# Projecting V with stationary weights in an attention kernel, and filling the output sums by DMA

## The diff under test

V of 126 of the 128 batch-and-head units is projected with the weights of one head stationary and 512 tokens moving, 12 matmuls of 512 columns where there were 24 of 256. It then has the head's columns on the partitions. VectorE turns its 32x32 blocks out of PSUM, SyncE's queue stores the result to DRAM and loads it back in four pieces, and ScalarE and VectorE split it one unit later than before, from SBUF. The first two half batches keep the old form. The output sums are filled with the out bias by DMAs that GpSimd issues, eight at the start and one behind each finished tile of the first three groups; the first addition then reads the sum like all others, and `bO_all` goes.

```diff
+    v_rows = nc.dram_tensor("v_rows", [P, SEQ], F32).ap()
+        v_raw = sb("v_raw", [QB, TT, B])
...
 # SyncE
+            def turn_v(n, k):
+                u = held(sp, n * 4 + k)
+                wait_apart(sp, v_turned, u)
+                sp.dma_start(v_rows, v_raw[:].rearrange("p a t c -> p (a t c)")).then_inc(v_stored, 16)
+                wait_apart(sp, v_stored, u * 16)
+                for q in range(QB):
+                    rows = v_rows.rearrange("(a k) (b c) -> k a b c", a=QB, b=QB)[:, :, q, :]
+                    sp.dma_start(v_raw[q * B:(q + 1) * B].rearrange("p a t c -> p (a t c)"), rows).then_inc(v_loaded, 16)
...
                 for k in range(4):
+                    if not (early and n == 0 and k == 0 or last and k == 3):
+                        turn_v(n, k)
                     if not (last and k == 3):
                         turn(n, k)
...
 # TensorE
+            def project_v_turned(b, h):
+                for kt in range(KT):
+                    tokens = slice(b * SEQ, (b + 1) * SEQ)
+                    last = product(q_ps[:], wv_hi[:, kt, h, :], wv_lo[:, kt, h, :],
+                                   xT_hi[:, kt, tokens], xT_lo[:, kt, tokens], kt == 0, kt == KT - 1)
+                last.then_inc(v_made, 1)
...
-                        pe.wait_ge(v_lo_done, 1 if first and k == 0 else n * 4 + 2 + k)
+                        if first and k == 0:
+                            pe.wait_ge(v_lo_done, 1)
+                        else:
+                            pe.wait_ge(v_turned, u)
                         project_qk(0, nh, nb)
...
-                        project_v(1 if k < 2 else 0, h)
+                        project_v_turned(1 if k < 2 else 0, h)
...
 # ScalarE, behind the split of z
+            def split_turned_v(n, k):
+                u, b, h = n * 4 + k, 0 if k in (0, 3) else 1, (k + 1) % 2
+                act.wait_ge(v_loaded, u * (16 * QB))
+                nc.scalar.activation(v_last[:, b, h * E:(h + 1) * E].rearrange("p (a c) -> p a c", a=QB), v_raw[:, :, TT - 1, :], ACT.Copy)
+                nc.scalar.activation(v_hi[:, b, :, h * E:(h + 1) * E].rearrange("p t (a c) -> p t a c", a=QB),
+                                     v_raw[:].rearrange("p a t c -> p t a c"), ACT.Copy).then_inc(v_hi_done, 1)
...
-                    if not (last and k >= 2):
-                        split_v(1 if k < 2 else 0, h, n * 4 + 3 + k)
...
 # GpSimd
+            def fill_sums(tile):
+                pool.dma_start(acc[:, tile, :], bass.AP(b_O.tensor, b_O.offset, [[0, P], [1, D]])).then_inc(acc_filled[tile], 16)
+
+            for tile in range(GT):
+                fill_sums(tile)
...
                     pool.dma_start(out_rows[:, ds(nth, 1), :].rearrange("p t d -> p (t d)"), xres[:, slot, :]).then_inc(out_stored[slot], 16)
+                    fill_sums(tile)
...
 # VectorE
+            def turn_v(n, k):
+                u = n * 4 + k
+                dve.wait_ge(v_made, u + 3)
+                if not (isinstance(n, int) and n == 0 and k == 0):
+                    dve.wait_ge(v_lo_done, u + 2)
+                nc.vector.transpose(v_raw[:].rearrange("p q t c -> p t q c"),
+                                    q_ps[:].rearrange("p (t q c) -> p t q c", q=QB, c=B)).then_inc(v_turned, 1)
+
+            def rest_turned_v(n, k):
+                u, b, h = n * 4 + k, 0 if k in (0, 3) else 1, (k + 1) % 2
+                dve.wait_ge(v_hi_done, u + 2)
+                hi, lo = (v[:, b, :, h * E:(h + 1) * E].rearrange("p t (a c) -> p t a c", a=QB) for v in (v_hi, v_lo))
+                nc.vector.tensor_tensor(lo, v_raw[:].rearrange("p a t c -> p t a c"), hi.bitcast(F32), ALU.subtract).then_inc(v_lo_done, 1)
...
-                if group == 0:
-                    dve.wait_ge(bcast_loaded, 32)
-                elif group is not None:
-                    dve.wait_ge(final_step, group * GT - GT + tile + 1)
-                before = acc[:, tile, :] if group is None else bO_all[:]
-                nc.vector.tensor_tensor(acc[:, tile, :], o_ps[tile % 2][:], before, ALU.add).then_inc(acc_done, 1)
+                if group is not None:
+                    dve.wait_ge(acc_filled[tile], group * 16 + 16)
+                nc.vector.tensor_tensor(acc[:, tile, :], o_ps[tile % 2][:], acc[:, tile, :], ALU.add).then_inc(acc_done, 1)
...
+                    if not (begin or last and k == 3):
+                        rest_turned_v(n, k)
...
-                        rest_v(1 if k < 2 else 0, h, n * 4 + 3 + k)
+                        turn_v(n, k)
```

More of the change, by code:

```diff
@@ L124, in attention_gated_ffn @@
         half_y, tanh_y = (t[:].rearrange("p k c -> p (k c)") for t in (quant_v, quant_m))
-        bO_all, half_bias = sb("bO_all", [D]), sb("half_bias", [D])
+        half_bias = sb("half_bias", [D])
         mask = sb("mask", [SEQ])
@@ L174, in attention_gated_ffn @@
         v_made, v_hi_done, v_lo_done = sem("v_made"), sem("v_hi_done"), sem("v_lo_done")
+        v_turned, v_stored, v_loaded = sem("v_turned"), sem("v_stored"), sem("v_loaded")
+        acc_filled = [sem(f"acc_filled{t}") for t in range(GT)]
         scores_made = sem("scores_made")
@@ L320, in _ @@
             load_chunk(1)
-            for row, every in ((b_O, bO_all), (ffn_b, half_bias)):
-                sp.dma_start(every[:], bass.AP(row.tensor, row.offset, [[0, P], [1, D]])).then_inc(bcast_loaded, 16)
+            sp.dma_start(half_bias[:], bass.AP(ffn_b.tensor, ffn_b.offset, [[0, P], [1, D]])).then_inc(bcast_loaded, 16)
             sp.wait_ge(wv_lo_done, 1)
@@ L516, in pair @@
                     if not (first and k == 0):
-                        owner, pb, ph = (n, (k - 1) // 2, (k - 1) % 2) if k > 0 else (n - 1, 1, 1)
-                        weigh_v(u - 1, pb, ph, owner * 4 + 2 * pb + 2)
+                        pb, ph = ((k - 1) // 2, (k - 1) % 2) if k > 0 else (1, 1)
+                        weigh_v(u - 1, pb, ph, 2 if first and k < 3 else u)
                     if next_group is not None and h == 1:
@@ L555, in _ @@
                 project_last_out(t, 0)
-            weigh_v(4 * n - 1, 1, 1, (n - 1) * 4 + 4)
+            weigh_v(4 * n - 1, 1, 1, 4 * n)
             for t in range(TT):
@@ L688, in pair @@
                             split_x(b, t, next_group * GT + b * TT + t + 1)
+                    if not (begin or last and k == 3):
+                        split_turned_v(n, k)
                     if early and n == FFN_PAIR - 1 and k == 3:
@@ L703, in pair @@
                     if k == 1 and not last:
+                        act.wait_ge(v_made, n * 4 + 4)
                         split_wv(n + 1)
@@ L950, in scales @@
                 link(nc.vector.tensor_scalar(half_scale[:], scale_xw[:, 0:1], scale_xw[:, 1:2], 0.5, ALU.mult, ALU.mult))
-                dve.wait_ge(bcast_loaded, 32)
+                dve.wait_ge(bcast_loaded, 16)
                 nc.vector.tensor_scalar(half_bias[:], half_bias[:], 0.5, None, ALU.mult)
```

## The program it belongs to

```
xn = layernorm(x)                                  # x: (8, 512, 512)
q, k, v = xn@W_Q + b_Q, xn@W_K + b_K, xn@W_V + b_V # 16 heads, each 512 -> 128
attn = softmax(causal(q k^T / sqrt(128)))
s = (attn v) summed over heads through W_O + b_O
g = silu(dequant(fp8(xn)) @ dequant(fp8(ffn_weight))^T + ffn_bias)
out = x + s * g
```

## Where the time went without the edit

| | |
|---|---|
| median of the timed runs | 1978.41 us |
| profiled execution: its own time, span | 1977.02 us, 1974.4 us |
| granted TensorE clock | 0.998 |
| TensorE matmuls busy | 1950.1 us (99% of the span) |
| VectorE, ScalarE, GpSimd busy | 1448.7, 1286.2, 420.3 us |
| the chain that ended last | TensorE 95%, VectorE 3%, ScalarE 1%, issue 1%, DMA 1% |
| longest wait of TensorE's matmuls, in total | 5.2 us (three waits for `pT_lo` on VectorE) |
| SyncE's queue waiting for VectorE's turned probabilities | 1137.2 us in 127 waits |
| 16 DMA engines, hardware queue | 45.2% of the span |

### Profiler output for the unedited kernel

The page is one execution under the profiler, slowest core; times in us unless marked ns, Lnnn a source line. Parts: engine busy times, 40 slices in busy tenths (PEclk is TensorE's granted clock), DMA queues, the critical chain, the costliest instruction groups (busy, mean ns, idle before and its releaser), DMA issues.

```text
span 1974.4 us, 34607 instructions
## 1 busy us (share of the span) xinstructions
PE 1950.1 (99%) x10824; PEld 1696.9 (86%) x10824; DVE 1448.7 (73%) x3398; ACT 1286.2 (65%) x2976; POOL 420.3 (21%) x245
## 2 busy tenths in 40 slices
PE   8999999999999999999999999999999999999997
PEld 7888888888888888888888888888888888888886
DVE  6888877777776767766877667677687776676776
ACT  4777756666666666666666666666666666666664
POOL 1111112211531111122251121111235112211113
PEclk9999999999999999999999999999999999999999
DMA  6655354443754344444465543444447444434432
GB/s 187 179 138 164 102 179 136 111 113 102 237 163 123 106 120 126 122 135 121 118 213 153 136 123 101 122 128 122 136 125 214 129 137 134 124 101 120 130 102 96
DMA packets 215214, 267.86 MB, mean 136 GB/s; under 512 B 14496, under 2 KB 177872, under 8 KB 215120
## 3 DMA queue, kind: packets, MB, share of 16 engines
q1 hardware_dynamic: 210960, 253.05, 45.2%
q0 software_dynamic: 4160, 13.63, 2.1%
HBM read 175.01 MB, written 91.62 MB: 135 GB/s over the span
## 4 chain that ended last, share of the span: by engine, by line
PE 95%; DVE 3%; ACT 1%; issue 1%; DMA 1%; SPq 0%; DVEq 0%; POOL 0%; ACTq 0%
PE q_ps L351 12%; PE q_ps L353 12%; PE q_ps L352 12%; PE o_ps L353 6%; PE o_ps L351 6%; PE k_ps L351 6%; PE k_ps L352 6%; PE k_ps L353 6%; PE o_ps L352 6%; PE z_ps L351 4%; PE z_ps L353 3%; PE z_ps L352 3%; PE scores_ps L351 3%; PE scores_ps L352 3%; PE scores_ps L353 3%; PE k_ps L428 1%
## 5 line engine op out<-in xcount | busy, mean ns | idle before, releaser
L655 ACT ACTIVATE probs<-probs,least 128x128 f32<-128x128 f32 (+3 forms) x512 | 283.5, 556 | 244.5 <-DVE least L1105 242.5
L351 PE MATMUL q_ps<-wv_hi,xT_hi 128*128 128x256 f32 x1016 | 297.7, 293 | 1.0 <-DVE q_lo L889 1.0
L353 PE MATMUL q_ps<-wv_hi,xT_lo 128*128 128x256 f32 x1016 | 287.5, 283 | 0.0
L352 PE MATMUL q_ps<-wv_lo,xT_hi 128*128 128x256 f32 x1016 | 287.3, 283 | 0.0
L732 POOL TENSOR_TENSOR wo_lo<-raw_qk,wo_hi 128x1024 fp32r<-128x1024 f32 x32 | 76.8, 2401 | 932.2 <-ACT wo_hi L574 905.9
L732 POOL TENSOR_TENSOR wqk_lo<-raw_qk,wqk_hi 128x1024 fp32r<-128x1024 f32 x64 | 161.9, 2529 | 505.6 <-ACT wqk_hi L566 495.2
L1064 DVE TENSOR_TENSOR pT_lo<-turned,pT_hi 128x512 fp32r<-128x512 f32 x254 | 189.5, 778 | 80.9 <-ACT pT_hi L637 80.8
L671 ACT ACTIVATE probs<-probs,rowinv 128x128 f32<-128x128 f32 (+3 forms) x512 | 245.9, 560 | 0.7 <-DVE rowinv L1115 0.7
L1084 DVE STREAM_TRANSPOSE turned<-probs 128x128 f32<-128x128 f32 x762 | 236.2, 370 | 0.0
L1105 DVE CUSTOM_DVE_ANT_0 probs<-scores_ps,mask 128x128 f32<-128x128 f32 (+3 forms) x512 | 224.0, 487 | 6.7
L351 PE MATMUL q_ps<-xT_hi,wqk_hi 128*128 128x512 f32 x512 | 206.6, 404 | 0.3 <-DVE v_lo L895 0.3
(11 more groups left out here) (153 smaller groups left out, 4508.7 us busy)
## 6 DMA issues: line engine op xcount, KB each, us to landing
turned_rows<-turned SPq DMA_DIRECT2D x127, 640.0 KB, 3.0
turned<-turned_rows SPq DMA_DIRECT2D x508, 160.0 KB, 3.4
raw_qk<-in_L_attn_W_Q_dram SPq DMA_DIRECT2D x64, 256.0 KB, 3.9
raw_qk<-in_L_attn_W_K_dram SPq DMA_DIRECT2D x64, 256.0 KB, 4.3
raw_v<-in_L_attn_W_V_dram SPq DMA_DIRECT2D x32, 512.0 KB, 5.1
raw_qk<-in_L_attn_W_O_dram SPq DMA_DIRECT2D x32, 512.0 KB, 4.8
xn<-in_L_attn_x_dram SPq DMA_DIRECT2D x9, 1024.0 KB, 9.4
gate<-in_L_attn_x_dram SPq DMA_DIRECT2D x6, 1024.0 KB, 8.4
```

What stands on the lines that cost most here:

```text
L351: nc.tensor.matmul(ps, left_hi, right_hi, start=first, stop=False, skip_group_check=True)
L352: nc.tensor.matmul(ps, left_hi, right_lo, start=False, stop=False, skip_group_check=True)
L353: return nc.tensor.matmul(ps, left_lo, right_hi, start=False, stop=last, skip_group_check=True)
L655: e = nc.scalar.activation(probs[:, cols], probs[:, cols], ACT.Exp, bias=least[:, i:i + 1], scale=-1.0, accum_out=rowsum[:, i:i + 1])
```

## Forecast, written ahead of the run

TensorE was taken to bound the kernel, its matmuls busy for 99% of the span. The sum was 1978.4 - 18.9 (cheaper V projection) + 2 (early pairs) = about 1961.5 us, between 1955 and 1973.

## Timing with the edit

Run time went up by 2.9%.

The changed kernel took 2035.90 us (2033.01 to 2045.09, four runs) beside 1980.42 us for the kernel before in the same comparison: ratio 1.0288, 95% interval 1.0251 to 1.0324. It is slower by 55.5 us. The profiled execution took 2033.01 us with a span of 2030.9 us; the granted clock fell from 0.998 to 0.989 in the mean.

What follows compares the result with a forecast made beforehand.

Steps and rivals of the forecast that it cites:

- A shorter V projection shortens the end, by 0.15 us in each of 126 units, 18.9 us.: On TensorE, V's projection falls from 2.88 to 2.73 us, saving 0.15 us in each of 126 units, 18.9 us.
- SyncE's queue idles 9 us a turning, so both round trips fit in a unit.: SyncE's queue idles 1137 us over 127 turnings, 9 us each, so V's and the probabilities' trips fit in 15 us.
- V is used two units later.: V's added round trip through DRAM has time, since V is used two units later; no cost was added for it.
- The bias fills come long before the additions; I count them as nothing.: The DMA fills with the out bias come long before the additions that need them, so they were priced at nothing.
- The early pairs are the tight place, by VectorE's share; I give back 2 us.: In early pairs VectorE is busy 52.24 of 60 us; 0.8 us more per unit makes 92%, costing 2 us.
- The strongest way to the other side: V's trip, ahead on the queue, delays the probabilities 0.2 us a unit: 25 us lost, 1985 us; chance of slower 0.09.

## Looking back

### Why the prediction was wrong

The forecast was 1961.5 us, and the kernel took 2035.9. The main cause is that two things it priced at nothing, V's trip through DRAM and the fills of the sums, each cost more than the projection saves. Without V's trip the changed kernel took 2006.4 us, 29.5 us less; without the 24 later fills 2015.2 us, 20.7 us less; without either 1984.4 us, 51.5 us less and 4.9 us above the kernel before that ran beside it. Below, the early pairs are the first seven of the 32, and the changes of group are the closing pair of a group and the two pairs behind it, nine in all.

- "A shorter V projection shortens the end, by 0.15 us in each of 126 units, 18.9 us." The mechanism was right and its size a little high. Undisturbed pairs went from 59.97 to 59.47 us, 0.125 us a unit, which would make some 15.8 us in 126 units (an estimate); the fifteen pairs away from the start, the end and the changes of group gained 7.6 us. The other pairs gained nothing in the end, since their waits were longer than the gain.
- "SyncE's queue idles 9 us a turning, so both round trips fit in a unit." This is the first step that failed: a mean over 127 units stood for each of them. In an undisturbed pair the trips fit. In early pairs and at the changes of group the queue has megabytes of x and weights ahead of V's store, which landed after 10 to 12 us in four such places (4.5 us in the median). In the kernel before these loads were in the same places, but no V had to pass them.
- "V is used two units later." True of TensorE, but not of the two engines between. ScalarE stood 9.3 us for a reload at the start of a group, VectorE 9.3 us for ScalarE, and TensorE 7.3 us for VectorE, which had to turn the next V out of the bank that the next q needs. Slack counts at the first in-order engine that waits and not at the last reader. TensorE waited 34.1 us in all for the turning of V, and 10.0 us once the trip was left out.
- "The bias fills come long before the additions; I count them as nothing." The second step that failed. The comparison was with the reader of the filled sum, while the price lay with the load issued behind the fill in GpSimd's queue. The kernel before with the fills alone took 2012.1 us, 32.2 us more; with each fill moved behind the next load, 1992.1 us. GpSimd's waits for that load were 46.4 us before, 84.1 with the fills ahead and 46.8 with them behind. Its late chain then met VectorE: in one place two subtractions that take 1.46 us took 6.73. In the changed kernel itself that meeting hardly occurs (no single subtraction of this kind took over 2.01 us, against 6.50 us with the fills alone), so how the later fills cost 20.7 us there stays open; without them TensorE's wait for the turning of V fell from 34.1 to 20.6 us.
- "The early pairs are the tight place, by VectorE's share; I give back 2 us." The place was right, and the reason was the smaller part. These pairs lost 14.9 us, where the forecast set those 2 us against some 4 us of cheaper projection in them; with all of VectorE's new work they lost 5.6 us without V's trip and 3.0 us without trip and later fills.
- The strongest way to the other side was named as V's trip delaying the probabilities by 0.2 us a unit, 1985 us. The trip was the right suspect, and it does hold the probabilities up: at the change of group where TensorE stood longest they were turned by 1041.61 and stored from 1049.97 on, behind V's reload, and TensorE's waits for their low part rose from 5.2 to 17.5 us in all. But the loss is nothing in most units and up to 10 us in a few, the larger part of TensorE's waits came by the turning of V (34.1 of 72.5 us), and the fills were not among the suspects.

That x alone is what blocks V's trip was a theory of the study, and it fell: with the two loads of x issued two pairs later the changed kernel still took 2029.6 us, 6.3 us less. In that run V's low part took 6.99 us beside GpSimd, where it takes 0.69 us alone. The new form of V made this possible: its low part was made from PSUM and SBUF before, and is now made from two operands in SBUF. In the old form, in the kernel before with the fills behind the next load, it took 0.67 us at 1038.23 in the midst of a GpSimd subtraction (1036.75 to 1039.21). The Trainium skill, "SBUF — State Buffer", section "SBUF: two separate sides", says that VectorE and GpSimd share one pair of SBUF ports as an exclusive lock, which a VectorE instruction with two SBUF inputs contends for against a GpSimd instruction that reads SBUF. The traces agree on which instructions are held: the 6.99 us here, the 6.73 us with the fills alone and the 3.72 us of V's low part with trip and fills both gone were such instructions, each beside GpSimd's subtractions.

How much of the trip's 29.5 us is the wait for data and how much the meetings with GpSimd, no run separates. In the changed kernel V's low part was held once, for 2.79 us; with the trip left out it took 3.69 to 6.98 us in four units, so the 29.5 us may be less than what the waiting for data costs.

Nor is it shown why the projection's gain stays away with trip and later fills both gone. By the undisturbed pairs that kernel should have gained some 15.8 us and it took 4.9 us more: about 20 us are lost to what remains, the new form of V, VectorE's added work and the eight fills at the start. TensorE's waits were 18.4 us longer there than in the kernel before. The two longest at the changes of group, 3.63 and 3.38 us, lie behind VectorE instructions held for 4.50 and 3.72 us beside GpSimd.

### What to carry to other kernels

Before adding a DMA round trip, look at the worst stretches of its queue, such as changes of stage with megabytes in flight, and not at the queue's mean idle time; and count slack to the first engine that waits for it in order. A transfer that nobody waits for can still be dear if something that is waited for is issued behind it: putting the fills behind the next load brought their price from 32.2 to 12.6 us. When an operand moves from PSUM to SBUF, or GpSimd's chain shifts in time, check which VectorE instructions now run beside GpSimd.

### What the runs showed of the hardware

- VectorE's hold-up beside GpSimd could last longer than one GpSimd instruction. With trip and fills left out, V's low part began at 516.85, 1.03 us after a GpSimd subtraction of 2.40 us, and ended at 520.57, behind that subtraction, a DMA issue and a multiplication of 1.27 us that ended at 520.01. In the kernel with the fills alone two subtractions of VectorE from 1053.68 to 1060.41 outlasted GpSimd's row of work, which ended at 1059.11. It was not always so: in the changed kernel V's low part began at 1567.28, 0.15 us after a GpSimd subtraction, and ended at 1570.07, 0.56 us behind that one; GpSimd's next subtraction, from 1569.48 on, took 2.83 us, where such a one takes 2.40 in the median.
- Stops of TensorE are paid twice. In the changed kernel TensorE stood for 7.30 us up to 1055.81, after a stretch at a granted clock of 1.00. From 1055.80 to 1060.00 the granted clock was 0.50 of 2.4 GHz, so that stretch ran at 1.2 GHz, and the first matmul took 0.80 us, not 0.40; from 1062 to 1070 the clock was 1.00 again.
